# In the attention layers TensorE makes the products of two batches ahead of the projections of both, and the expert ranks come one turn later

**Profiler page.** The page is one execution under the profiler, slowest core; times in us unless marked ns, Lnnn a source line. Parts: engine busy times, 40 slices in busy tenths (PEclk is TensorE's granted clock), DMA queues, the critical chain, the costliest instruction groups (busy, mean ns, idle before and its releaser), DMA issues. The chain is left out here.

```text
span 2112.4 us, 36268 instructions
## 1 busy us (share of the span) xinstructions
PE 1984.2 (94%) x10882; PEld 1696.3 (80%) x10882; DVE 1524.8 (72%) x4585; ACT 1310.8 (62%) x3164; POOL 472.8 (22%) x767
## 2 busy tenths in 40 slices
PE   6899999999999899999699999999999998999992
PEld 5799899889889677888577888898888886677762
DVE  4587887887787498877548788888788784555555
ACT  3676777777777487888347787777777773222220
POOL 0000000000000277776002113223223122233331
PEclk9999999999999899999899999999999999999996
DMA  5454144144230210010417555465455441899995
GB/s 175 164 206 183 45 189 183 54 180 183 65 151 1 109 63 23 24 56 4 135 49 195 146 153 155 142 162 154 132 153 167 111 120 35 259 312 314 316 292 176
DMA packets 131636, 302.89 MB, mean 143 GB/s; under 512 B 19467, under 2 KB 77195, under 8 KB 122635
## 3 DMA queue, kind: packets, MB, share of 16 engines
q1 hardware_dynamic: 105626, 208.67, 29.9%
q0 software_dynamic: 25840, 92.15, 15.6%
HBM read 208.77 MB, written 91.97 MB: 142 GB/s over the span
## 5 line engine op out<-in xcount | busy, mean ns | idle before, releaser
L877 DVE TENSOR_TENSOR l_e_lo<-l_T,l_e_hi 128x512 fp32r<-128x512 f32 (+3 forms) x624 | 369.6, 620 | 226.7 <-ACT l_e_hi L1013 226.4
L1013 ACT ACTIVATE l_e_hi<-l_T 128x512 fp32r<-128x512 f32 (+1 forms) x624 | 317.6, 582 | 296.0 <-PE l_T L710 295.9
L710 PE MATMUL l_T<-ident,l_E 128*128 128x128 f32 (+1 forms) x2496 | 300.5, 269 | 6.7 <-DVE l_e_lo L877 5.9
L1005 ACT ACTIVATE l_E<-l_E,l_negm 128x512 f32<-128x512 f32 (+1 forms) x416 | 298.2, 729 | 9.8 <-DVE l_negm L861 9.6
L710 PEld LDWEIGHTS l_T<-ident,l_E 128*128 128x128 f32 (+1 forms) x2496 | 274.4, 140 | 23.8 <-issue 13.2
L690 PE MATMUL l_S<-l_ctxT_hi,l_q_hi 128*128 128x512 f32 (+3 forms) x624 | 262.9, 421 | 6.2 <-DVE l_mx L855 3.5
L737 PE MATMUL l_O<-l_e_hi,l_ctxN_hi 128*128 128x384 f32 (+1 forms) x704 | 253.9, 361 | 2.7 <-DVE xnT L904 2.7
L739 PE MATMUL l_O<-l_e_hi,l_ctxN_lo 128*128 128x384 f32 (+1 forms) x704 | 244.7, 348 | 0.0
L738 PE MATMUL l_O<-l_e_lo,l_ctxN_hi 128*128 128x384 f32 (+1 forms) x704 | 244.3, 347 | 0.0
L1605 ACT ACTIVATE s_sq<-s_ps 128x512 f32<-128x512 f32 (+1 forms) x364 | 215.5, 598 | 40.9 <-PE s_ps L1518 15.6
L692 PE MATMUL l_S<-l_ctxT_hi,l_q_lo 128*128 128x512 f32 (+3 forms) x624 | 237.5, 381 | 0.0
(11 more groups left out here) (298 smaller groups left out, 4098.4 us busy)
## 6 DMA issues: line engine op xcount, KB each, us to landing
token_rows<-zero SPq DMA_DIRECT2D x56, 1024.0 KB
ex_wgu<-in_wgu SPq DMA_DIRECT2D x101, 352.0 KB
ex_wd<-in_wd SPq DMA_DIRECT2D x101, 192.0 KB
l_side<-r_rows POOLq DMA_DIRECT2D x32, 564.1 KB, 4.3
ex_rows<-token_rows SPq DMA_DIRECT2D x101, 128.5 KB, 6.0
l_ctxT_raw<-in_ctxT SPq DMA_DIRECT2D x16, 722.0 KB, 6.9
l_ctxN_raw<-in_ctxN SPq DMA_DIRECT2D x16, 704.0 KB
l_q_raw<-q_rows SPq DMA_DIRECT2D x42, 192.0 KB, 4.9
```

Source lines behind the costliest of these rows:

```text
L710: ins = pe.transpose(T_ps[c][0:w, 128 * j:128 * j + rows], E[0:rows, buffer_of(b, t), lo:lo + w], ident[0:rows, 0:rows])
L877: dve.tensor_tensor(e_lo[:, TB * c:TB * c + n, at:at + rows], T_ps[c][:, 0:128 * n].rearrange("p (j q) -> p j q", j=n)[:, :, 0:rows], e_hi ...
L1005: act.activation(E[0:rows, buffer_of(b, t), lo:lo + w], said, ACT.Exp, bias=negm[0:rows, t:t + 1], accum_out=den[0:rows, kk, c:c + 1]).the ...
L1013: act.activation(e_hi[:, TB * c:TB * (c + 1), at:at + rows], T_ps[c][:, :].rearrange("p (j q) -> p j q", j=TB)[:, :, 0:rows], ACT.Copy).th ...
```

**Timings so far.**

| | us |
|---|---|
| time, median of 3 runs (2122.36 to 2127.18) | 2124.58 |
| the profiled execution: its time / its span | 2114.19 / 2112.4 |
| TensorE busy over the span | 1984.2 |
| VectorE busy over the span | 1524.8 |
| ScalarE busy over the span | 1310.8 |
| inside layer 0's attention, 80 to 620: TensorE / VectorE busy | 529.58 / 433.76 |
| inside layer 1's attention, 1180 to 1640: TensorE / VectorE busy | 448.90 / 375.96 |

**Task.**

```python
# layer 1, attention
q = rmsnorm((x @ Wq).reshape(B, Sq, H, D), gq)
k = rmsnorm((ctx @ Wk).reshape(B, Skv, H, D), gk)
v = (ctx @ Wv).reshape(B, Skv, H, D)
attn = softmax(einsum('bqhd,bkhd->bhqk', q, k) * scale)
x = x + einsum('bhqk,bkhd->bqhd', attn, v).reshape(B, Sq, H * D) @ Wo
# layer 1, experts: routing
scores = softmax(x_norm @ gate_w.T)
topk_w, topk_ids = top_k(scores, 6)
topk_w = topk_w / (sum(topk_w) + EPS)
```

**Change tried.**

`rest` is split: the projections of both batches run behind the spreading, products and transposes of both. This changes the order in turns 2, 5 and 6 of a batch. The product that makes the ranks moves from turn 28 to turn 29 of the routing table, and VectorE's steps 18 to 31 and GpSimd's scatters move one turn with it.

```diff
-                    for n in range(BUFS, NB * TILES_B + 9):
+                    for n in range(BUFS, NB * TILES_B + 10):
...
                     if 2 <= u < TILES_B + 2:
                         for c in range(3):
                             turn(b, 3 * (u - 2) + c)
+
+                def projections(b, u):
                     for g in range(4):
                         i = u - (GROUP_LAST[g] + NORMALISE)
                         if 0 <= i < 2:
...
                         if lag:
                             rest(b - 1, u + TILES_B)
                         rest(b, u)
+                        if lag:
+                            projections(b - 1, u + TILES_B)
+                        projections(b, u)
 
                 def drain():
                     for u in range(TILES_B, TILES_B + 7):
                         route(TILES_B * (NB - 1) + u)
                         rest(NB - 1, u)
+                        projections(NB - 1, u)
...
-              (27, 0): (14,), (27, 1): (15,), (27, 2): (16, 17), (28, 2): (18,), (29, 0): (19,),
-              (29, 1): (20,), (29, 2): (21,), (30, 0): (22,), (30, 1): (23,), (30, 2): (24,), (31, 0): (25,),
-              (31, 1): (26,), (31, 2): (27,), (32, 0): (28,), (32, 1): (29,), (32, 2): (30,), (33, 0): (31,)}
-    PE_AT = {24: 0, 25: 1, 28: 2}
+              (27, 0): (14,), (27, 1): (15,), (27, 2): (16, 17), (29, 2): (18,), (30, 0): (19,),
+              (30, 1): (20,), (30, 2): (21,), (31, 0): (22,), (31, 1): (23,), (31, 2): (24,), (32, 0): (25,),
+              (32, 1): (26,), (32, 2): (27,), (33, 0): (28,), (33, 1): (29,), (33, 2): (30, 31)}
+    PE_AT = {24: 0, 25: 1, 29: 2}
...
-    POOL_AT = {32: (0, 1), 33: (2, 3), 34: (4, 5)}
+    POOL_AT = {33: (0, 1), 34: (2, 3), 35: (4, 5)}
```

**Forecast.** The prediction took TensorE to set the pace in both attention layers. It summed 8 + 4.5 - 1.3 = 11.2 us saved, cut to 10.5 us for returning waits, giving 2114 us, range 2108 to 2121.

**Outcome.** Run time went down by 1.0%.

The change made the kernel faster by about 1%; the gain is 1.9 to 2.6 times the one that was forecast. At first it took 2096.05 us (median of 4 runs, 2092.9 to 2098.91) against 2123.47 us (4 runs, 2113.62 to 2127.18), a ratio of 0.9897 (95% interval 0.9871 to 0.9923). In a second comparison it took 2097.64 us (6 runs) against 2117.95 us (11 runs), a ratio of 0.9919 (0.9897 to 0.994). The traced executions have spans of 2112.4 us before and 2094.1 us after, 18.3 us less.

The account below looks back on a forecast made before the run.

Parts of the forecast that it names:

- The projections' wait: Turn 5, both layers: heads wait 10.4 us for VectorE's scaling; the spreading will run inside that wait, saving 8 us.
- The ranks' wait at turn 2: Turn 2: the rank product waits 5.9 us in all for three remainders; a turn later they are done, saving 4.5 us.
- The late ranks in the drain of layer 1: End of layer 1's attention: six scatters start some 8 us later, ending past VectorE's last addition; adds about 1.3 us.
- Some of the gain was to come back as waits in turns 2 to 5: Turns 2 to 5: TensorE gets further ahead of VectorE, so waits return; 11.2 us saved becomes 10.5 us.
- the feared wait of turn 3's transposes for the ranks: Turn 3: third transposes 2 us late in six batches, turn 5's wait only moved: about 2133 us; slower 0.06.
- the sentence that the change is worth what it takes out of TensorE's waits: Both attention layers: TensorE sets the pace, so the gain is its removed waits, taken as 8 and 4.5 us.

**Why the prediction was wrong: the direction was right, the size half of it or less.**

The forecast was 2114 us, 10.5 us less than before, within 2108 to 2121. Measured were 2096.05 and 2097.64 us, 27 and 20 us less than before in the two comparisons. A part of the distance is the starting point: the forecast was counted from 2124.58 us, the median of three runs, and 32 later runs of the kernel before had medians of 2117 and 2118 us. Counted from these, the forecast would have been 2107 us, still 9 us too much.

The main cause of the gain is the one that was named: in turn 5 of a batch (which has 13 turns, one for each tile of scores) TensorE now spreads the next batch's reciprocals while VectorE scales the group that the projections need. With only that spreading moved, the kernel took 2105.91 us against 2117.03 (ratio 0.9942, 0.992 to 0.9964), about half of the whole gain. What was missed, in the order of the prediction's terms:

- The projections' wait was taken as 8 us of 10.4. Turn 5 became 0.76 to 0.77 us shorter in both layers, 14 batches, 10.7 us. The term was a quarter too small. Outside the drains (the turns behind a layer's last scores) the wait was 9.0 us (0.55 to 0.58 us a batch in layer 0, 0.48 to 0.82 us in layer 1), and all but 0.8 us of it went; the spreading's first product took 0.41 us behind the projections and now takes 0.22, 2.7 us over 14 batches, which the forecast left out.
- The ranks' wait at turn 2 was taken as 4.5 us. On top of the moved projections the ranks' move shortens a batch of layer 1 from 80.14 to 79.44 us, 4.2 us over six. But it wasn't seen that this depends on the other half: with the ranks moved alone the kernel took 2116.29 us against 2117.03 (ratio 0.9995, 0.9978 to 1.0011), since routing steps on VectorE then delay turn 8 by 0.7 us.
- The late ranks in the drain of layer 1 were to cost 1.3 us, with scatters that start 8 us later; they started 6.4 us later in it, and the drain became 2.3 us longer, and 2.6 us shorter again with the last batch's ranks at their old turn. The experts didn't start when the last scatter was issued (1749.8 us) but 3.1 us later; the 2.3 us are 3.5 us of this, less 1.2 us by which VectorE's last addition came earlier in the drain. Not foreseen either: in both traces of the changed kernel the granted clock was 0.50 for 6.8 us right behind the experts' start, after TensorE's 4.4 to 4.5 us of idle time, where before it was 1.00.
- Some of the gain was to come back as waits in turns 2 to 5, 0.7 us. It hardly did: beside the spreading's 0.18 us at turn 2, which was foreseen, the only new idle time there is 0.14 us ahead of turn 5's first context product in six batches of layer 1, the 0.8 us above. Turn 3 grew by 0.45 us, 0.10 of it by the order of the projections and 0.3 by the ranks' own products, and the feared wait of turn 3's transposes for the ranks didn't appear.
- The step that failed is the sentence that the change is worth what it takes out of TensorE's waits. A wait was priced at its idle time alone, and the clock at nothing. In the kernel before, products behind the 0.9 us wait of turn 2 in layer 1 ran at 1.2 GHz in two of six batches in one trace and four of six in another, 1.6 us each, 3.1 and 6.2 us; and the drain of layer 0 had 0.72 of its clock over 12 us where after it has 1.00, 2.7 us. The cue was in the profile before, in turns of 10.9 us among turns of 9.3; the granted clock of 1.00 that stands there for layer 1's attention is a mean over 460 us, in which a stretch of 0.58 over 4.1 us is rounded away.

Put together for the first pair of traces: 10.7 + 4.2 + 3.1 + 2.7 - 2.3 = 18.4 us, against 18.3 us between the spans. For the second pair the same sum gives 10.7 + 4.2 + 6.2 + 2.7 - 2.4 = 21.4 us, against 17.3; stages that the change doesn't touch differ by some us either way from trace to trace. From a layer's first score product to the first product of the next stage, both layers together, the kernel after was 17.1 us shorter in the first pair and 21.3 us in the second; the rest of the program was 1.2 us shorter and 4.0 us longer. So the first sum meets the spans to 0.1 us partly by luck.

That products behind the wait ran at the lower clock is measured, and so is that after the change they don't. That the wait of turn 2 alone brings this isn't shown: with only the projections or only the spreading moved that wait stays, and the one trace of each has no such stretch. The times of the kernel before also spread more, 2110.74 to 2124.04 us against 2096.82 to 2100.97 after in one comparison. In 21 other runs of it the mean granted clock was 0.979 in the three of 2110.79, 2114.24 and 2115.51 us, and 0.974 and 0.975 in the two of 2126 us; where those two lost it no trace shows.

The Trainium skill's page "TensorE: Matmul & The Clock Gate" (section "A second HAM failure mode: psum-queue depth-cycling") says that short idles of TensorE between groups of matmuls, if frequent, can make its clock swing between its levels. The traces agree in part: 0.58 and 0.61 of the clock in stretches behind waits of 0.9 us, and 1.00 where the wait is gone; but here the wait comes once in some 80 us, and in six of twelve batches the clock stayed full behind it.

The Trainium skill's page "Perfetto Trace Analysis" (section "Optimization Strategy") advises to find the gaps on the engine that bounds and let the work that they wait for start sooner or end faster. Here that work, VectorE's scaling, didn't start sooner; other work of TensorE that didn't need it went into the gap, and turn 5 lost 0.77 us.

**What to carry to other kernels.**

When the engine that bounds waits for an event, look among its own next instructions for some that don't need it and put them ahead: six small products of 0.78 us covered waits of 0.5 to 0.8 us in 14 places. Before counting such a wait at its idle time, compare the same instructions behind it from one repetition to the next; where they are longer in some, look at the granted clock over those few us, not over the stage: the wait may cost clock as well. A step moved by a turn lands on other engines too: ask what those engines then deliver late, and what is left of the move in the last round, where no later turn hides it.

**What the runs showed of the hardware.**

- A wait of 0.9 us on TensorE, in an otherwise full stretch, was followed by products at a granted clock of 0.58: 4.1 us against 2.6 us for the same products a batch later. It happened in six of twelve batches of two traces with both waits (turn 2's and turn 5's), and in none of the six traces with either wait gone; two of these six keep the wait of turn 2, and both are of quick executions.
- The drain of layer 0 ran at 0.72 to 0.75 of the clock over 12 to 13.5 us in the three traces whose turn 5 has its full wait, and took 35.3 to 35.4 us; in the five where that wait is filled it ran at 1.00 over 12 us and took 32.6 us, with the same instructions. Why the loop ahead decides this isn't settled.
- Where GpSimd's scatters ran to the end of a stage, the next stage began 3.1 us behind the end of the last one's issue (1749.8 to 1752.95 us; 3.10 to 3.13 us in three traces of two kernels), though VectorE's last instruction ended 2.8 to 2.9 us before. Where the scatters ended over 6 us earlier, it began 0.5 us behind VectorE's last addition.
- Behind TensorE's 4.4 to 4.5 us of idle time in that place the granted clock was 0.50 for 6.8 us, right behind the experts' start, in both traces of the kernel after; the first 80 products into ex_gu_ps and ex_y_ps took 29.7 us instead of 28.3. With only the spreading moved the clock also fell within the experts' first 17 us, without that idle time, so it isn't the only cause.
